# Attention masks added up by TensorE in PSUM from bf16 instead of by GpSimd in SBUF, in a fused attention and mixture-of-experts layer

## The chip, the cores and the metric

The kernel runs on one core of one Trainium2 chip. The metric is device time in microseconds (us). Before the change three runs took 227.43, 227.53 and 228.11 us, with a median of 227.53. Engine names are those of the profile: PE is TensorE's matmul side and PEld its weight loads, DVE is VectorE, ACT is ScalarE, POOL is GpSimd, SP is SyncE, and SPq and POOLq are the streams in which they issue DMAs.

## The reference

The input is 4 sequences (B) of 256 tokens (S) of 256 features (D), 1024 tokens in all. The layer has two halves:

```python
qp = ctx @ Wq.T + bq; kp = ctx @ Wk.T + bk             # 64 features (H)
scores = (qp @ kp.T) / 8 * layernorm(x)                # 256 x 256 for each sequence
scores = where(attn_mask | key_padding_mask, -inf, scores)
x = x + softmax(scores)
z = layernorm(x)
x = x + mixture_of_64_experts(z, top 4) + two_shared_experts(z)
```

The attention mask is one 256 x 256 array of booleans for all sequences; the key mask has one row of 256 booleans for each sequence. The kernel stands in for "minus infinity" by adding -1e30 for each mask that is set.

## The kernel before, in words

The 1024 tokens are 8 tiles of 128 tokens (NT), two (TPB) for each sequence, so sequence b owns tiles 2b and 2b+1. Every engine has its own program written out by hand, and the engines wait for each other by counting semaphores; nothing is reordered by a planner. An engine runs its own instructions strictly in the order of its program, so that order is what matters around the change.

**SP** issues the loads one after the other: the projection inputs (`proj`, L254), x of sequence 0 (L255), the key mask (L256, read four times 256 bytes but broadcast to all 128 partitions, 128 KB), the attention mask (L257, 64 KB), x of the other sequences (L259), router data, the shared experts and then the weights of the experts.

**POOL** first fills constants (L303 to L318) and counts them in `const_ok`. Then for each sequence it computes the reciprocal deviation of the first layer norm (L333) and, one sequence behind, `add_masks` (L326): it adds the scaled attention mask `aneg` and the scaled key mask `kneg`, both f32 in SBUF, into `mb`, a 128 x 512 tile for each sequence, and counts them in `mask_ok`. After the fourth comes an iota of 128 x 1024 (L338), and later the deviations of the second layer norm (L344).

**ACT** copies the projections out of PSUM into `qkT` (L416), two blocks of 512 tokens with two instructions each; between the blocks it scales the attention mask into `aneg` (L413). Then come the centred x (`qc`, L422), the exponentials (L437), and the second normalisation (L428).

**DVE** runs the statistics of x (`stats`, L539 to L544), the scaling of the key mask into `kneg` (L600, between the statistics of sequences 0 and 1), then `scores(b)`: L557 multiplies the scores in PSUM by `qc` into `sc`, L563 (two instructions for each sequence, one for each tile) adds `mb` and takes the maximum of each row, and L567 negates the maxima. `finish(b)` (L573 to L590) waits for the exponentials and makes the softmax, the sum with x and the new statistics. The order is: statistics of 0 to 3, scores(0), scores(1), finish(0), scores(2), finish(1), scores(3), finish(2), finish(3).

**PE** runs two projection matmuls into PSUM banks 0 and 1 (L893), then the scores of the four sequences into banks 4 to 7 (L899): two f32 matmuls for each sequence, each of which shows as two records in the trace, so four records for each sequence and 16 in all. Then it waits for the constants and transposes the normalised z of each sequence through banks 0 to 3 (L939). Router logits, the task network, the ranking of the choices and the experts follow.

Two lines tell what DVE waits for before the mask is used:

```python
dve.wait_ge(score_x, b + 1)
dve.wait_ge(mask_ok, 2 + b)
```

The program text, as far as the change touches it:

Of the kernel before, what the change touches and what calls it, by code (L numbers as in the profile page):

```python
# [20 lines left out]
U8 = mybir.dt.uint8  # L21
# [38 lines left out]
def build_xattn_moe(nc, x, proj, amask, kmask, router, task, b2, rbias, shared, wgu, wd, out):  # L60
# [3 lines left out]
    with ExitStack() as ctx:  # L64
# [3 lines left out]
        def sem(name):  # L68
            return ctx.enter_context(nc.semaphore(name))
# [17 lines left out]
        kmask_sb = sb("kmask_sb", [P, B * S], U8)  # L87
# [7 lines left out]
        mb = hsh[:, 2:4, :].rearrange("p a (b s) -> p a b s", b=B)  # L95
# [3 lines left out]
        kneg = z[:, 0:B, :].rearrange("p b t -> p (b t)")  # L99
        aneg = z[:, B:B + TPB, :]  # L100
# [11 lines left out]
        ones_bf = sb("ones_bf", [P, P], BF16)  # L112
        tri = sb("tri", [P, P], BF16)
# [70 lines left out]
        const_ok, warm_ok, aneg_ok, mask_ok = sem("const_ok"), sem("warm_ok"), sem("aneg_ok"), sem("mask_ok")  # L184
# [68 lines left out]
        def _(sp):  # L253
            sp.dma_start(proj_sb[0:H, :], proj).then_inc(ld_proj, 16)  # L254
            sp.dma_start(xs[:, 0:TPB, :], x_rows(x, 0)).then_inc(ld_x[0], 16)  # L255
            sp.dma_start(kmask_sb[:, :], kmask.partition_broadcast(P)).then_inc(ld_kmask, 16)  # L256
# [44 lines left out]
        def _(pool):  # L301
# [4 lines left out]
            g.memset(ones_bf[:, :], 1.0).then_inc(const_ok, 1)  # L306
            g.iota(lanes[:, :, :], [[1, P], [0, GJ]], base=0, channel_multiplier=0, allow_small_or_imprecise_dtypes=True).then_inc(const_ok, 1)
# [3 lines left out]
            pool.wait_ge(const_ok, 3)  # L311
# [5 lines left out]
            pool.wait_ge(const_ok, 8)  # L317
# [3 lines left out]
            def add_masks(b):  # L321

                if b == 0:
                    pool.wait_ge(aneg_ok, 1)
                    pool.wait_ge(mask_ok, 1)
                g.tensor_tensor(mb[:, :, b, :], aneg, kneg[:, b * S:(b + 1) * S].unsqueeze(1).broadcast_to([P, TPB, S]),  # L326
                                ALU.add).then_inc(mask_ok, 1)

            for b in range(B):
                t = slice(TPB * b, TPB * (b + 1))  # L330

                pool.wait_ge(var1, b + 1)
                g.tensor_tensor(rstd1[:, t], veps[:, 0, t], mhalf[:, t], ALU.pow).then_inc(rstd1_ok, 1)  # L333

                if b >= 1:
                    add_masks(b - 1)
            add_masks(B - 1)
# [68 lines left out]
        def _(act):  # L406
            a = nc.scalar

            for blk in range(2):
                if blk == 1:  # L410

                    act.wait_ge(ld_mask, 16)
                    a.activation(aneg, amask_sb[:, :, :], ACT.Identity, scale=-BIG).then_inc(aneg_ok, 1)  # L413
                act.wait_ge(proj_ps, blk + 1)
                for w in range(2):
                    a.activation(qkT[0:H, w, blk * 512:(blk + 1) * 512], pb[blk][w * H:(w + 1) * H, :], ACT.Identity,  # L416
                                 bias=proj_sb[0:H, N + 2 * H + w:N + 2 * H + w + 1]).then_inc(qk_sb, 1)
# [109 lines left out]
        def _(dve):  # L527
# [23 lines left out]
            def scores(b):  # L551
                sl = sc[:, b % 2, :, :]
                dve.wait_ge(score_ps, b + 1)
                dve.wait_ge(qc_ok, TPB * (b + 1))
                if b >= 2:
                    dve.wait_ge(x1_ok, TPB * (b - 1))
                v.scalar_tensor_tensor(sl, pb[4 + b][:, :].rearrange("p (c t) -> p c t", c=TPB), float(H) ** -0.5,  # L557
                                       qc[:, TPB * b:TPB * (b + 1), :], ALU.mult, ALU.mult).then_inc(score_x, 1)
                dve.wait_ge(score_x, b + 1)
                dve.wait_ge(mask_ok, 2 + b)  # L560
                for c in range(TPB):
                    i = TPB * b + c
                    v.tensor_tensor_reduce(sc[:, b % 2, c, :], sc[:, b % 2, c, :], mb[:, c, b, :], 1.0, SENTINEL,  # L563
                                           ALU.add, ALU.max, smax[:, i:i + 1]).then_inc(score_m, 1)
                t = slice(TPB * b, TPB * (b + 1))
                dve.wait_ge(score_m, TPB * (b + 1))
                v.tensor_scalar(nmax[:, t], smax[:, t], -1.0, None, ALU.mult).then_inc(nmax_ok, 1)  # L567
# [30 lines left out]

            dve.wait_ge(ld_kmask, 16)
            v.tensor_scalar(kneg[:, :], kmask_sb[:, :], -BIG, None, ALU.mult).then_inc(mask_ok, 1)  # L600
# [10 lines left out]
            for b in range(2, B):  # L611
                scores(b)
                if b == 2:
                    dve.wait_ge(mask_ok, 1 + B)
                shift2(b - 2)
                finish(b - 1)
# [272 lines left out]
        def _(pe):  # L889
# [281 lines left out]
```

## Time and profile before

| | |
|---|---|
| median of three runs | 227.53 us |
| the profiled execution: device time, and its span | 228.99 us, 227.2 us |
| its mean granted TensorE clock | 0.943 of full |
| PE busy | 179.3 us (79% of the span) |
| DVE busy | 131.8 us (58%) |
| POOL busy | 111.4 us (49%) |
| ACT busy | 85.8 us (38%) |
| the chain that ended last, by engine | PE 44%; DVE 16%; issue 14%; ACT 8%; POOL 7%; DMA 5% |
| the four mask sums on POOL (L326) | 5.4 us busy, 9.1 to 16.0 us of the span |

Busy time is the time in which an engine has an instruction in flight. The chain is followed back from the last instruction: at each step to what released it, or to the instruction ahead of it on its own engine. "Issue" is time in which an engine waited for nothing that the profile shows. The attention is the first 33 us of the span; the routing ends near 62 us and the experts fill most of the rest.

### The profile page before, as it was taken

Reading aid. Unit: us, or ns where it says so; the run is one execution under the profiler, and the core shown is the slowest. Engines: PE = TensorE matmul, PEld = TensorE weight load, DVE = VectorE, ACT = ScalarE, POOL = GpSimd, SP = SyncE. Lnnn points to the kernel's source line nnn. Section 1 sums busy time; section 2 is a strip of 40 time slices with the busy share of each in tenths; the row PEclk is TensorE's granted clock in tenths of the full one; section 3 lists DMA queues with packets and bytes.
Section 4 is the critical chain, followed back from the end, with each engine's and each line's share of the span. In section 5 each row is a group of like instructions: output and inputs, shape, how many; then the busy total and the mean of one; then the engine's idle time right before and its main releaser. Section 6 shows DMA issues by size and latency. Waiting matters only on the chain.

```text
span 227.2 us, 4118 instructions
## 1 busy us (share of the span) xinstructions
PE 179.3 (79%) x964; PEld 125.8 (55%) x965; DVE 131.8 (58%) x528; ACT 85.8 (38%) x270; POOL 111.4 (49%) x121
## 2 busy tenths in 40 slices
PE   1970489998899999988969768788997979979600
PEld 0540378545267877766759646666773448437400
DVE  2999941757957658687776525554450260196451
ACT  2736695145136644354345424444452210120000
POOL 6692120010774455645656535556500777577750
PEclk9999999998559999999999999999999999999675
DMA  6999999990223434433523233333322233335342
GB/s 147 308 374 348 349 368 365 371 350 15 64 83 97 120 94 130 149 119 105 151 88 118 66 89 100 107 100 95 92 92 92 77 97 106 92 106 147 118 115 69
DMA packets 29825, 34.50 MB, mean 152 GB/s; under 512 B 4248, under 2 KB 27561, under 8 KB 29680
## 3 DMA queue, kind: packets, MB, share of 16 engines
q1 hardware_dynamic: 25392, 25.90, 34.7%
q0 software_dynamic: 4416, 8.41, 13.6%
q8 instruction: 7, 0.11, 0.3%
q14 instruction: 10, 0.08, 0.1%
HBM read 27.99 MB, written 9.96 MB: 167 GB/s over the span
## 4 chain that ended last, share of the span: by engine, by line
PE 44%; DVE 16%; issue 14%; ACT 8%; POOL 7%; DMA 5%; another core or an unknown queue 2%; ACTq 1%; POOLq 1%; DVEq 0%; SPq 0%
PE pb L1086 10%; PE pb L1050 8%; POOL z L394 7%; PE pb L1017 5%; PE pb L1054 5%; PE pb L928 3%; PE pb L1073 3%; PE pb L987 3%; DMA z<-y_slots,slot_i 2%; DVE xs L864 2%; DMA proj_sb<-in_proj 2%; ACT hsh L422 2%; DVE xgT L810 2%; PE pb L1075 2%
## 5 line engine op out<-in xcount | busy, mean ns | idle before, releaser
L362 POOL DMA_INDIRECT xg<-z_rows,tok x32 | 33.0, 1032 | 32.4 <-PE pb L1017 13.9
L394 POOL DMA_INDIRECT z<-y_slots,slot_i x32 | 32.6, 1018 | 23.2 <-DMA y_slots<-ysb 12.5
L374 POOL DMA_INDIRECT xg<-z_rows,tok_now x28 | 28.0, 1000 | 23.1 <-DVE tok_now L812 12.4
L1086 PE MATMUL pb<-wd_sb,hT 128*128 128x256 f32 (+1 forms) x120 | 37.8, 398 | 0.0
L810 DVE COPY xgT<-pb 128x256 f32<-128x256 f32 x60 | 25.3, 423 | 20.7 <-PE pb L1017 14.4
L928 PE MATMUL pb<-zT,shared_sb 128*128 128x512 f32 x64 | 32.3, 659 | 0.7 <-ACT ysb L518 0.7
L499 ACT ACTIVATE sg<-pb 128x64 f32<-128x64 f32 x60 | 13.5, 224 | 42.0 <-PE pb L1050 23.2
L518 ACT ACTIVATE ysb<-pb 128x256 f32<-128x256 f32 x60 | 23.1, 385 | 13.9 <-PE pb L1086 9.2
L1017 PEld LDWEIGHTS pb<-ident,xg 128*128 128x128 f32 x120 | 22.6, 198 | 8.7 <-issue 5.3
L1017 PE MATMUL pb<-ident,xg 128*128 128x128 f32 x120 | 25.3, 294 | 2.1 <-issue 1.4
L1050 PE MATMUL pb<-wgu_sb,xgT 128*64 128x128 f32 x256 | 22.4, 299 | 0.3 <-DVE xgT L810 0.2
L864 DVE SCALAR_TENSOR_TENSOR xs<-z,wgt,xs 128x256 f32<-128x256 f32 x32 | 15.5, 483 | 11.0 <-DMA z<-y_slots,slot_i 9.1
L1054 PE MATMUL pb<-wgu_sb,xgT 128*128 x112 | 18.2, 285 | 4.5 <-DVE xgT L810 4.0
L928 PEld LDWEIGHTS pb<-zT,shared_sb 128*128 128x128 f32 x64 | 12.8, 207 | 15.4 <-issue 15.3
L1086 PEld LDWEIGHTS pb<-wd_sb,hT 128*128 128x128 f32 x120 | 19.7, 204 | 2.1 <-issue 0.8
L1122 PE MATMUL pb<-shared_sb,hsh 128*128 128x256 f32 x64 | 16.3, 415 | 4.9 <-DVE xs L871 2.0
L824 DVE TENSOR_TENSOR hh<-sg,pb 64x64 f32<-64x64 f32 x64 | 13.8, 216 | 10.1 <-ACT sg L499 6.2
L829 DVE SCALAR_TENSOR_TENSOR hh<-sg,parity,pb 128x64 f32<-128x64 f32 x56 | 13.2, 277 | 10.6 <-issue 6.8
L1054 PEld LDWEIGHTS pb<-wgu_sb,xgT 128*128 128x128 f32 x112 | 14.8, 192 | 6.6 <-issue 6.2
L508 ACT ACTIVATE hT<-pb 128x128 f32<-128x128 f32 x60 | 16.5, 276 | 4.4 <-PE pb L1075 2.6
L1122 PEld LDWEIGHTS pb<-shared_sb,hsh 128*128 128x128 f32 x64 | 13.0, 207 | 8.8 <-DVE xs L871 2.4
L469 ACT ACTIVATE qkT<-pb 128x512 f32<-128x512 f32 x8 | 4.8, 597 | 33.6 <-PE pb L928 28.0
(166 smaller groups left out, 242.5 us busy)
## 6 DMA issues: line engine op xcount, KB each, us to landing
wgu_sb<-in_wgu SPq DMA_DIRECT2D x8, 1024.0 KB, 10.6
y_slots<-ysb SPq DMA_DIRECT2D x60, 128.0 KB
wd_sb<-in_wd SPq DMA_DIRECT2D x4, 1024.0 KB, 12.0
shared_sb<-in_shared SPq DMA_DIRECT2D x1, 1536.0 KB, 8.4
xs<-in_x SPq DMA_DIRECT2D x4, 256.0 KB, 4.1
z_rows<-z SPq DMA_DIRECT2D x4, 256.0 KB, 9.3
out<-xs SPq DMA_DIRECT2D x8, 128.0 KB
xg<-z_rows,tok POOLq DMA_INDIRECT x32
```

The source lines that it names most:

```text
L362: g.indirect_dma_start(xg[:, n, :], None, z_dram, bass.IndirectOffsetOnAxis(ap=tok[:, t:t + 1], axis=0), bounds_check=N - 1, oob_is_err=Fa ...
L374: g.indirect_dma_start(xg[:, n, :], None, z_dram, bass.IndirectOffsetOnAxis(ap=tok_now[:, n:n + 1], axis=0), bounds_check=N - 1, oob_is_er ...
L394: g.indirect_dma_start(z[:, j % NC, :].bitcast(I32), None, y_dram, bass.IndirectOffsetOnAxis(ap=slot_i[:, 0, j:j + 1].bitcast(U32), axis=0 ...
L518: a.activation(ysb[:, n, :], pb[4 + m % 2][:, 0:D], ACT.Identity).then_inc(y_sb, 1)
L810: v.tensor_copy(xgT[:, n, :, :], pb[n][:, 0:D].rearrange("p (c n) -> p c n", c=DC)).then_inc(xT_sb, 1)
L864: v.scalar_tensor_tensor(xs[:, i, :], z[:, j % NC, :], wgt[:, j:j + 1], xs[:, i, :], ALU.mult, ALU.add).then_inc(mixed, 1)
L928: ins = t.matmul(pb[2 * (n % 2) + g][:, :], sgu_sb[:, i, g, h, hc * P:(hc + 1) * P], zT[:, h, blk * 512:(blk + 1) * 512], start=(h == 0), ...
L1017: ins = t.transpose(pb[n][:, h * P:(h + 1) * P], xg[:, m, h::DC], ident[:, :])
L1050: ins = t.matmul(pb[2 + n][h, 0:2 * F], xgT[:, n, c, h], wgu_sb[:, 2 * q + g, c, :], start=(c == 0), stop=(c == DC - 1))
L1054: ins = t.matmul(pb[2 + n][:, 0:2 * F], xgT[:, n, h, :], wgu_sb[:, bass.ds(gu_of[k], 1), h, :].rearrange("p o f -> p (o f)"), start=(h == ...
L1086: t.matmul(pb[4 + n][:, 0:D], hT[:, n, :], wd_sb[:, q, :] if pair else wd_sb[:, bass.ds(d_of[k], 1), :].rearrange("p o d -> p (o d)"), sta ...
L1122: ins = t.matmul(pb[4 + i % 4][:, 0:D], hsh[:, q, i * P:(i + 1) * P], sd_sb[:, q, :], start=(q == 0), stop=(q == NSH * DC - 1))
```

## The change: what it does, and the diff

The sum of the two masks is made by PE in PSUM. ACT scales both masks by -1e30 into bf16 tiles: `km_bf`, four rows of 256, as its very first instruction, and `am_bf`, 128 x 512, where `aneg` was made. PE multiplies the bf16 identity by `am_bf` and adds a second matmul whose four-row stationary operand picks row b of `km_bf` and repeats it on all partitions. The sum of sequence b goes into PSUM bank b, and DVE's L563 reads it from there. PE's order becomes scores(0), scores(1), masks(0), scores(2), scores(3), masks(1), masks(2), masks(3). POOL no longer adds masks but fills one more constant, `ident_bf`. DVE no longer scales the key mask. The key mask is loaded as four rows (1 KB), and that load now stands ahead of the load of x of sequence 0.

```diff
-        kmask_sb = sb("kmask_sb", [P, B * S], U8)
+        kmask_sb = sb("kmask_sb", [B, S], U8)
+        am_bf = sb("am_bf", [P, TPB, S], BF16)
+        km_bf = sb("km_bf", [B, S], BF16)
+        ident_bf = sb("ident_bf", [P, P], BF16)
...
             sp.dma_start(proj_sb[0:H, :], proj).then_inc(ld_proj, 16)
+            sp.dma_start(kmask_sb[:, :], kmask).then_inc(ld_kmask, 16)
             sp.dma_start(xs[:, 0:TPB, :], x_rows(x, 0)).then_inc(ld_x[0], 16)
-            sp.dma_start(kmask_sb[:, :], kmask.partition_broadcast(P)).then_inc(ld_kmask, 16)
             sp.dma_start(amask_sb[:, :, :], amask.rearrange("(c p) t -> p c t", p=P)).then_inc(ld_mask, 16)
...
+            g.memset(ident_bf[:, :], 0.0).then_inc(const_ok, 1)
+            g.affine_select(out=ident_bf[:, :], in_=ident_bf[:, :], compare_op=ALU.not_equal, fill=1.0, base=0,
+                            pattern=[[-1, P]], channel_multiplier=1).then_inc(const_ok, 1)
...
-                g.tensor_tensor(mb[:, :, b, :], aneg, kneg[:, b * S:(b + 1) * S].unsqueeze(1).broadcast_to([P, TPB, S]),
-                                ALU.add).then_inc(mask_ok, 1)
...
+            act.wait_ge(ld_kmask, 16)
+            a.activation(km_bf[:, :], kmask_sb[:, :], ACT.Identity, scale=-BIG).then_inc(mask_bf, 1)
             for blk in range(2):
                 if blk == 1:
                     act.wait_ge(ld_mask, 16)
-                    a.activation(aneg, amask_sb[:, :, :], ACT.Identity, scale=-BIG).then_inc(aneg_ok, 1)
+                    a.activation(am_bf[:, :, :], amask_sb[:, :, :], ACT.Identity, scale=-BIG).then_inc(mask_bf, 1)
...
-                dve.wait_ge(mask_ok, 2 + b)
+                dve.wait_ge(mask_ps, b + 1)
                 for c in range(TPB):
                     i = TPB * b + c
-                    v.tensor_tensor_reduce(sc[:, b % 2, c, :], sc[:, b % 2, c, :], mb[:, c, b, :], 1.0, SENTINEL,
+                    v.tensor_tensor_reduce(sc[:, b % 2, c, :], sc[:, b % 2, c, :], pb[b][:, c * S:(c + 1) * S], 1.0, SENTINEL,
                                            ALU.add, ALU.max, smax[:, i:i + 1]).then_inc(score_m, 1)
...
-            dve.wait_ge(ld_kmask, 16)
-            v.tensor_scalar(kneg[:, :], kmask_sb[:, :], -BIG, None, ALU.mult).then_inc(mask_ok, 1)
...
-            for b in range(B):
+            def scores(b):
                 pe.wait_ge(qk_sb, 2 * (b // 2 + 1))
...
-            pe.wait_ge(const_ok, 9)
+            def masks(b):
+                t.matmul(pb[b][:, :], ident_bf[:, :], am_bf[:, :, :].rearrange("p c s -> p (c s)"),
+                         start=True, stop=False, skip_group_check=True)
+                t.matmul(pb[b][:, :].rearrange("p (c s) -> p c s", c=TPB), ident_bf[0:B, b:b + 1].broadcast_to([B, P]),
+                         km_bf[:, :].unsqueeze(1).broadcast_to([B, TPB, S]), start=False, stop=True,
+                         skip_group_check=True).then_inc(mask_ps, 1)
+            scores(0)
+            scores(1)
+            pe.wait_ge(const_ok, 11)
+            pe.wait_ge(mask_bf, 2)
+            masks(0)
+            scores(2)
+            scores(3)
+            for b in range(1, B):
+                masks(b)
```

## Rows read from the trace of the kernel before

**Rows 1.** Chain that ended last, 0 to 40 us: start us, us, what.

```profile
0.82 4.01 DMA proj_sb<-in_proj
...
33.53 1.13 PE pb L939 x4
```

**Rows 2.** Timeline of DVE, 5.5 to 22.1 us: start us, us, engine, line, operation.

```profile
6.59 0.69 DVE L600 TENSOR_SCALAR z<-kmask_sb 128x1024 f32<-128x1024 uint8 x1
...
9.34 1.05 DVE L544 TENSOR_SCALAR veps<-mv 128x2 f32<-128x2 f32 x1
...
13.05 0.42 DVE L563 CUSTOM_DVE_ANT_0 sc<-sc,hsh 128x256 f32<-128x256 f32 x1
...
13.40 1.48 DVE L563 CUSTOM_DVE_ANT_0 sc<-sc,hsh 128x256 f32<-128x256 f32 x1
...
14.92 1.10 DVE L567 TENSOR_SCALAR nmax<-smax 128x2 f32<-128x2 f32 x1
...
16.72 0.43 DVE L563 CUSTOM_DVE_ANT_0 sc<-sc,hsh 128x256 f32<-128x256 f32 x1
...
18.00 0.17 DVE L575 RECIPROCAL rinv<-skeep 128x2 f32<-128x2 f32 x1
...
20.11 0.69 DVE L557 SCALAR_TENSOR_TENSOR sc<-pb,hsh 128x512 f32<-128x512 f32 x1
20.83 0.43 DVE L563 CUSTOM_DVE_ANT_0 sc<-sc,hsh 128x256 f32<-128x256 f32 x1
...
21.65 0.17 DVE L567 TENSOR_SCALAR nmax<-smax 128x2 f32<-128x2 f32 x1
...
22.00 0.17 DVE L575 RECIPROCAL rinv<-skeep 128x2 f32<-128x2 f32 x1
```

**Rows 3.** Timeline of POOL, 8 to 16 us.

```profile
9.10 1.26 POOL L326 TENSOR_TENSOR hsh<-z 128x512 f32<-128x512 f32 x1
...
13.17 2.83 POOL L326 TENSOR_TENSOR hsh<-z 128x512 f32<-128x512 f32 x2
```

**Rows 4.** Timeline of ACT, 8 to 12.3 us.

```profile
8.28 0.62 ACT L413 ACTIVATE z<-amask_sb 128x512 f32<-128x512 uint8 x1
...
10.22 2.06 ACT L422 ACTIVATE hsh<-xs,nmr,rstd 128x256 f32<-128x256 f32 x4
```

**Rows 5.** Line L899: duration ns min/median/max, then first and last start us.

```profile
L899 PE MATMUL pb<-qkT x16: 627/627/767, 8.5 to 15.0; 64*128 64x256 f32 x16
```

**Rows 6.** Timeline of PE, 41.5 to 52 us; x counts records.

```profile
41.91 3.78 PE L928 MATMUL pb<-zT,shared_sb 128*128 128x512 f32 x4
45.62 0.60 PE L967 MATMUL pb<-e_step,ones_bf 1*128 1x512 bf16 x1
46.16 0.61 PE L970 MATMUL pb<-chosen,tri 128*128 128x512 bf16 x1
46.56 1.58 PE L972 MATMUL pb<-chosen,ones_bf 128*128 128x448 bf16 x7
...
48.63 3.70 PE L928 MATMUL pb<-zT,shared_sb 128*128 128x512 f32 x8
```

**Rows 7.** Stretches: us, PE, PEld, DVE, ACT, POOL busy (x), PEclk, DMA share, GB/s.

```profile
42.00:50.00 8.00, 8.00 (x24) 3.31 (x25) 5.75 (x38) 2.37 (x4) 1.04 (x1) 1.00 1.09 371
50.00:60.00 10.00, 9.13 (x45) 4.55 (x43) 8.33 (x39) 3.63 (x10) 2.23 (x2) 0.74 0.16 52
```

**Rows 8.** SP's DMA issues, and the DMA table's KB each and us to landing.

```profile
1.45 0.57 SPq L255 DMA_DIRECT2D xs<-in_x  x1
...
kmask_sb<-in_kmask SPq DMA_DIRECT2D x1, 128.0 KB, 3.9
```

**Rows 9.** Lines L563, L871, L579: duration ns min/median/max, first and last start us.

```profile
L563 DVE CUSTOM_DVE_ANT_0 sc<-sc,hsh x8: 419/424/1478, 13.0 to 25.2; 128x256 f32<-128x256 f32 x8
...
L871 DVE TENSOR_TENSOR xs<-pb,xs x8: 412/418/425, 201.0 to 221.6; 128x256 f32<-128x256 f32 x8
...
L579 DVE SCALAR_TENSOR_TENSOR xs<-sc,rinv,xs x8: 479/482/485, 18.2 to 29.8; 128x256 f32<-128x256 f32 x8
```

More of the change, by code:

```diff
@@ L94, in build_xattn_moe @@
         qc = hsh[:, 0:2, :].rearrange("p a n -> p (a n)").rearrange("p (i d) -> p i d", d=D)
-        mb = hsh[:, 2:4, :].rearrange("p a (b s) -> p a b s", b=B)
         qkT = sb("qkT", [P, 2, N])
@@ L98, in build_xattn_moe @@
         sc = sb("sc", [P, 2, TPB, S])
-        kneg = z[:, 0:B, :].rearrange("p b t -> p (b t)")
-        aneg = z[:, B:B + TPB, :]
         xg = sb("xg", [P, XB, D])
@@ L183, in build_xattn_moe @@
         step_ok = sem("step_ok")
-        const_ok, warm_ok, aneg_ok, mask_ok = sem("const_ok"), sem("warm_ok"), sem("aneg_ok"), sem("mask_ok")
+        const_ok, warm_ok, mask_bf, mask_ps = sem("const_ok"), sem("warm_ok"), sem("mask_bf"), sem("mask_ps")
         proj_ps, qk_sb = sem("proj_ps"), sem("qk_sb")
@@ L309, in _ @@
             g.iota(e_step[:, :], [[STEP, E]], base=0, channel_multiplier=0, allow_small_or_imprecise_dtypes=True).then_inc(step_ok, 1)
-            pool.wait_ge(const_ok, 3)
+            pool.wait_ge(const_ok, 4)
+            g.affine_select(out=ident_bf[:, :], in_=ident_bf[:, :], compare_op=ALU.not_equal, fill=1.0, base=0,
+                            pattern=[[-1, P]], channel_multiplier=1).then_inc(const_ok, 1)
             g.affine_select(out=ident[:, :], in_=ident[:, :], compare_op=ALU.not_equal, fill=1.0, base=0,
@@ L316, in _ @@
             g.memset(tri_less[:, :], float(P)).then_inc(const_ok, 1)
-            pool.wait_ge(const_ok, 8)
+            pool.wait_ge(const_ok, 10)
             g.affine_select(out=tri_less[:, :], in_=tri_less[:, :], compare_op=ALU.is_gt, fill=0.0, base=0,
                             pattern=[[1, E]], channel_multiplier=-1).then_inc(const_ok, 1)
[L321 to L325, printed above, removed]
-                g.tensor_tensor(mb[:, :, b, :], aneg, kneg[:, b * S:(b + 1) * S].unsqueeze(1).broadcast_to([P, TPB, S]),
-                                ALU.add).then_inc(mask_ok, 1)
             for b in range(B):
@@ L333, in _ @@
                 g.tensor_tensor(rstd1[:, t], veps[:, 0, t], mhalf[:, t], ALU.pow).then_inc(rstd1_ok, 1)
-                if b >= 1:
-                    add_masks(b - 1)
-            add_masks(B - 1)
             g.iota(pair_lanes[:, :, :], [[STEP, 2], [1, HB], [0, GJ]], base=0, channel_multiplier=0,
@@ L612, in _ @@
                 scores(b)
-                if b == 2:
-                    dve.wait_ge(mask_ok, 1 + B)
                 shift2(b - 2)
@@ L1153 @@
         "amask": mask_SxS2_bk1,
-        "kmask": mask_BxS2_bf0.reshape(B * S),
+        "kmask": mask_BxS2_bf0,
         "router": np.concatenate([by_feature(L0_ffn_Wr.T).reshape(P, -1), by_feature(L0_ffn_te_W1.T).reshape(P, -1),
```

## The prediction, made before the changed kernel had run

> **What bounds the kernel now.** I read the page first and then the chain of waits. The attention, where the whole change lies, ends where PE transposes the last z at 33.53 us [rows 1]; behind it come the router, the ranking and the experts, each fed by the one before. So whatever moves that point moves the end, one for one, unless something later gives it back. What has to be found is which wait ends last between 5 and 33 us. For that I read the timelines of DVE, POOL, ACT and PE side by side.
>
> DVE has four instructions that are far too long for what they do. The one on 128 x 2 numbers at 9.34 takes 1.05 us, and a like one stands at 11.36; the second L563 of sequence 0 takes 1.48 us where the first took 0.42; the negation at 14.92 takes 1.10 us where the same one in a quiet stretch takes 0.17 (at 21.65) [rows 2]. Each ends when a mask sum of POOL ends: 9.10 + 1.26 = 10.36, 13.17 + 2.83 / 2 = 14.6 and 13.17 + 2.83 = 16.0 [rows 3], the middle one with L563's own time still behind it. So POOL's sums hold up DVE, and DVE is what the chain follows from 12.3 us to 28 us. DVE issues without a gap from the score product of sequence 1 on, and its pattern from L575 of finish(0) at 18.00 [rows 2] repeats every 4 us. L575 is therefore my marker: the shift at L575 is the shift of the end of the attention.
>
> **The change part by part.**
>
> *What the removal gives.* Without L600 (0.69 us) and the two stalls of some 0.9 us, DVE is done with the statistics well before 11 us instead of at 12.33. It then waits for ACT's first two centred tiles, half of the row of four that starts at 10.22 and takes 2.06, so until 11.25 [rows 4]. From the quiet pattern of sequence 2, L557 to L563 is 20.83 - 20.11 = 0.72, L563 to L567 is 0.82 and L563 to L575 is 22.00 - 20.83 = 1.17 [rows 2]. With a mask that is simply there, L563 of sequence 0 would start at 11.97 and L575 near 15 us, three microseconds early. The same L563 to L575 distance was 18.00 - 16.72 = 1.28 in the disturbed pattern, so 0.11 goes there too.
>
> *What the new matmuls cost, and where.* The mask of sequence b now comes from PE, whose score records start at 8.5 and 15.0, 6.5 / 15 = 0.433 us apart [rows 5]; one sequence has four, 1.73 us. PE is busy without a gap from 8.5 to 15.6, so every matmul put among them delays the ones behind. The nearest rows to a mask are the two 512-column bf16 matmuls at 45.62 and 46.16, which like the new pair accumulate into one bank and follow an f32 matmul. From start to start they take 0.54 and 0.40 us, 0.94 together, and the second ends 0.54 + 0.61 = 1.15 after the first starts [rows 6].
> - scores(0) and (1) end on PE at 8.5 + 8 x 0.433 = 11.97. masks(0) starts there, and its sum can be read at 11.97 + 1.15 = 13.12.
> - scores(2) and (3) run from 11.97 + 0.94 = 12.91 to 12.91 + 3.47 = 16.38.
> - masks(1) starts at 16.38, and its sum can be read at 17.53; with the 0.02 that DVE takes to start, L563 of sequence 1 starts at 17.55.
>
> DVE for its part would be ready much earlier. L563 of sequence 0 starts at 13.14 (before: 13.05), L567 follows at 13.96, L557 of sequence 1 near 14.1, and its L563 could start at 14.85. It then waits 2.7 us for PE, and since finish(0) stands behind it in DVE's order, the exponentials of sequence 0, ready near 15.2, are not used either. L575 comes at 17.55 + 1.17 = 18.72 against 18.00: 0.72 us later. masks(2) and (3) follow within 2 us, long before DVE's next L563, and cost nothing: PE has no other work there until the first z is ready.
>
> *How fast the clock is there.* The PEclk column says 1.00 for 42 to 50 us, yet the same L928 form comes as four records in 3.78 us at 41.91 and as eight in 3.70 us at 48.63 [rows 6, 7]: the lower level (1.2 GHz) first, the upper one later, under one reading of the column. The score records, 0.433 us for 256 columns against 0.46 for 512 in the fast row, are at the lower level. I price the masks at it. At the upper one a pair would take 0.47, both masks ahead of sequence 1 together 0.94 less, and L575 would come 0.22 earlier than before. From above, two matmuls that don't overlap at all take 2 x 0.61 = 1.22 instead of 0.94, 0.56 more for the two pairs: L575 is 1.28 later.
>
> *DVE's operand in PSUM.* No row has this form of L563 with the mask in PSUM. The nearest is L871, also two operands of 128 x 256 with one in PSUM: 418 ns against L563's 424. From the other side, L579 with both in SBUF takes 482 [rows 9], so forms of this size differ by up to 0.06 us. On the path are the two of each of sequences 1 to 3, six in all, so between -0.04 and +0.38 us. I take 0, by L871. The Trainium skill speaks against the change here: its page "VectorE: DVE Perf Modes", section on the TRN2 errata, gives 58 cycles at 0.96 GHz as the fixed part from SBUF and 120 from PSUM. By that rule, an estimate, each L563 grows by 0.065 us, six by 0.39, and the time would be 228.5. This trace does not agree for its own two-operand forms: 418 ns with PSUM is no more than 424 without.
>
> *The moved load and what it passes.* On SP the 1 KB key mask goes ahead of x of sequence 0, which was issued at 1.45 and is now issued some 0.45 later; the loads behind are where they were. DVE starts its statistics some 0.45 later, but it has over a microsecond to spare before 11.25. The projection inputs, which release PE at 0.82 + 4.01 = 4.83 [rows 1], share the DMA engines with x for less long. That can bring them between 0 and 0.3 us forward and everything on PE with them; I take 0.1. The key mask landed 3.9 us after its issue [rows 8], so it is there near 5.35. Scaling it takes ACT at most the 0.62 of the attention mask [rows 4], and ACT is idle until the projections at 7.0: hidden, with 1 us of cover. If that cover fails, all of PE's scores start later by what is missing. am_bf costs what aneg cost. POOL's extra memset and select fall into its idle time ahead of the first deviation, and its iota moves to about 11.3 to 13.2, beside DVE's wait.
>
> *The sum.* 0.72 from L575, 0 for the PSUM operand, -0.1 from the projection inputs: +0.6 us. The profiled execution took 228.99 us (span 227.2), 1.46 over the median, and the granted clock fell in it between 50 and 60 us [rows 7]; the durations I use are all ahead of that, so the shift is laid on the median: 227.53 + 0.6 = 228.1.
>
> **Rivals.**
> 1. *PE is faster than I price it, and the change gains.* Should the upper clock be granted from masks(0) on, scores(2) and (3) take 1.73 instead of 3.47 us from 12.91, masks(1) can be read near 15.2, and L575 comes at 16.4: 1.6 us earlier, 1.7 with the projection inputs. That is 225.8. The point from which it decides is a mask of sequence 1 readable before 16.7. For it: the clock did rise under bf16 work near 48 us [rows 6]. Against: PE was busy from 4.9 to 15.6 us without it. A smaller form, masks alone cheaper, ends near 227.2.
> 2. *The PSUM operand does cost*, up to 0.06 us on each of six: 228.5. Against: L871.
> 3. *Nothing is left of it at the end.* A shift of 0.6 us falls into the stretch where the granted clock is 0.74 in the mean [rows 7], and a stage there could come out shorter or longer by as much; or the two masks cost just what DVE's stalls did. 227.5.
> 4. *The change doesn't free DVE*, because POOL's deviations and iota still hold it up: worth nothing at sequence 0, since DVE waits for PE until 13.1 anyway; a form of the forecast.
>
> **How the numbers follow.** My forecast (PE's mask of sequence 1 is late, 227.2 to 228.9 with its bounds) has 0.47, rival 1 0.18, rival 2 0.12, rival 3 0.23. A measurement tells 0.3% from no change, which is 0.68 us, so 226.85 to 228.21. The forecast lies inside it with half its weight, rival 2 beyond it and rival 3 inside. Faster: 0.18. Slower: 0.12 and about 0.24 of the forecast's: 0.36. Same: 0.46. The range 226.4 to 229.0 takes in the forecast with all its bounds and the weaker half of rival 1.
>
> **What would show it.** The DVE timeline after should have no 1 us instruction on 128 x 2 numbers; an idle time of some 2.5 us ahead of the first L563 of sequence 1, released by PE's masks; that L563 at 17.4 to 17.6, and L575 near 18.6. PE's mask pairs should take 0.9 us each. The forecast is wrong if masks(1) is readable before 16.7 (faster), if L563 takes 0.48 instead of 0.42 (slower), or if the transposes of the last z are late by 0.6 and the end is not.

## The result, and the profile after

The changed kernel took 232.38 us (median of 10 runs, 230.91 to 234.66) where the kernel before took 227.50 (10 runs, 226.46 to 229.24). The ratio is 1.021, with a 95% interval of 1.017 to 1.025. So it is 4.9 us slower: the sign of the forecast sum, at eight times its size, and 3.4 us beyond the upper end of the range. (Ratios here leave out executions that are over 1.5% above the fastest of their kernel; in the table of the experiments a second ratio, of the means over all executions, stands beside them.)

The page of the kernel after, its span, busy times, granted clock and chain:

```profile
span 231.0 us, 4131 instructions
...
PE 183.0 (79%) x972; PEld 125.8 (54%) x973; DVE 127.4 (55%) x527; ACT 86.4 (37%) x271; POOL 105.2 (46%) x119
...
PEclk9999999998559999999999999999999999999755
...
PE 53%; DVE 15%; issue 11%; POOL 6%; DMA 6%; ACT 4%; POOLq 1%; another core or an unknown queue 0%; DVEq 0%; SPq 0%; ACTq 0%
```

The profiled execution took 232.75 us, its span is 231.0 against 227.2 before. It lies 0.4 us over its median, that of before lay 1.5 us over its own. So the traces can show 3.8 of the 4.9 us; the other 1.1 is the luck of which executions were profiled.

DVE's timeline of the kernel after, 8 to 24 us (start us, us, engine, line, operation, and in brackets the idle time before it and who ended it). L556 is the L563 of before, L560 its L567, L568 its L575:

```profile
9.55 0.17 DVE L537 TENSOR_SCALAR veps<-mv 128x2 f32<-128x2 f32 x1
...
13.46 0.42 DVE L556 CUSTOM_DVE_ANT_0 sc<-sc,pb 128x256 f32<-128x256 f32 x1 [1.35 <-PE pb L895]
...
14.26 0.17 DVE L560 TENSOR_SCALAR nmax<-smax 128x2 f32<-128x2 f32 x1
...
18.23 0.42 DVE L556 CUSTOM_DVE_ANT_0 sc<-sc,pb 128x256 f32<-128x256 f32 x1 [3.14 <-PE pb L895]
...
19.38 0.17 DVE L568 RECIPROCAL rinv<-skeep 128x2 f32<-128x2 f32 x1
```

The long instructions of [rows 2] are gone: 0.17 instead of 1.05 us at 9.55, 0.17 instead of 1.10 at 14.26, and L556 takes 0.42 with its mask in PSUM, as it did with both operands in SBUF. But ahead of the first L556 of sequence 1 DVE now waits 3.14 us, and L568 starts at 19.38 instead of 18.00. The view of the waits, 5 to 34 us (engine, tile, line, whom it waited for: us in total, times, longest us), has it in one line:

```profile
DVE sc L556 <- PE pb L895: 4.5, 2, 3.1
```

What DVE waits for is in PE's timeline of the kernel after (L887 scores, L893 and L895 the two matmuls of a mask, L944 the z transposes):

```profile
8.46 3.76 PE L887 MATMUL pb<-qkT 64*128 64x256 f32 x8
12.15 0.61 PE L893 MATMUL pb<-am_bf,ident_bf 128*128 128x512 bf16 x1
...
13.23 3.78 PE L887 MATMUL pb<-qkT 64*128 64x256 f32 x8
16.94 0.61 PE L893 MATMUL pb<-am_bf,ident_bf 128*128 128x512 bf16 x1
...
34.88 1.13 PE L944 MATMUL pb<-ident,z 128*128 128x128 f32 x4 [0.50 <-ACT z L421]
```

masks(1) starts at 16.94 and DVE can read its sum at 18.21. Behind L568 the attention has its old period of 4.0 us, so the lateness goes through: the last z transposes start at 34.88 against 33.53 [rows 1], 1.35 us later. That is the first loss.

The second is 140 us behind the change, where the code is the same. After the routed experts' last output (ysb) PE computes the last six units of the shared experts: three, four shared outputs (L1122), then three more and four more outputs. ACT's timeline there, of before (L518 writes the last ysb, L469 is the activation of a shared unit):

```profile
172.72 0.38 ACT L518 ACTIVATE ysb<-pb 128x256 f32<-128x256 f32 x1 [0.20 <-PE pb L1086]
...
183.93 0.60 ACT L469 ACTIVATE qkT<-pb 128x512 f32<-128x512 f32 x1 [2.84 <-issue]
196.62 0.60 ACT L469 ACTIVATE qkT<-pb 128x512 f32<-128x512 f32 x1 [12.10 <-PE pb L928]
```

and of after (the same two are L511 and L462):

```profile
173.47 0.38 ACT L511 ACTIVATE ysb<-pb 128x256 f32<-128x256 f32 x1 [0.20 <-PE pb L1091]
...
184.68 0.60 ACT L462 ACTIVATE qkT<-pb 128x512 f32<-128x512 f32 x1 [2.84 <-PE pb L933]
200.24 0.60 ACT L462 ACTIVATE qkT<-pb 128x512 f32<-128x512 f32 x1 [14.96 <-PE pb L933]
```

From the last ysb to the next-to-last of these rows it is 11.21 us in both. Then ACT waits 12.10 us for PE in the one and 14.96 in the other. From the last ysb to the last instruction that adds a choice, at 222.17 before and 225.38 after, it is 49.45 us before and 51.91 after: 2.46 us. With the 1.35 at the front this makes the 3.8 by which the spans differ, since what is left cancels: from the last z to the last ysb the kernel after is 0.6 us shorter, behind the last choice 0.6 longer. The clock is no rival for this loss: the granted clock is 1.00 from 172 to 210 us in both traces. What PE does meanwhile, before:

```profile
185.30 7.17 PE L1122 MATMUL pb<-shared_sb,hsh 128*128 128x256 f32 x32 [1.41 <-DVE hsh L794]
192.31 10.46 PE L928 MATMUL pb<-zT,shared_sb 128*128 128x512 f32 x24
```

and after:

```profile
186.10 7.17 PE L1127 MATMUL pb<-shared_sb,hsh 128*128 128x256 f32 x32 [1.47 <-DVE hsh L782]
193.12 7.03 PE L933 MATMUL pb<-zT,shared_sb 128*128 128x512 f32 x16
201.61 3.70 PE L933 MATMUL pb<-zT,shared_sb 128*128 128x512 f32 x8 [1.46 <-DVE hsh L782]
```

L1122 (L1127 after) takes 7.17 us in both, and the next unit, L928 (L933), begins 0.8 us apart, as the two kernels are at this point. Each unit is eight of these records. Before, PE runs on over all 24; after, it halts behind 16. That halt is a consequence: the third unit waits for DVE's L782, and that for ACT's late activation. What comes first is the signal of the first unit, for which ACT waits: it is 2.9 us later, on top of the 0.75 carried along, though PE's records start only 0.8 later. The ends of PE's records are modelled, so these rows can't say what PE did in between. And they are one execution of each kernel: in a second trace of the kernel before (r_before, below) PE halts behind 16 records too, so the 2.46 us are not the size of the loss, only the place to look at. What also differs is a row of the DMA queues. Their table has a queue that brings instructions (q8: packets, MB, share of the engines). Of before, 177.5 to 181 us:

```profile
q8 instruction: 1, 0.02, 1.7%
```

and of after, 174 to 177.5:

```profile
q8 instruction: 1, 0.02, 1.6%
```

It is the last block of code that PE fetches: at 179.5 us before, 6.7 after the last ysb and inside the shared units; at 175.2 after, 1.8 after the last ysb. That the blocks are PE's is read from their number: q8 has seven in the traces of before and after, and eight in those of e_tiny128 and e_tiny136, where PE's program is longer by just about one.

### The profile page after: what moved, and what is told of

Same layout as the page of the kernel before. It is cut to its first block, busy times and chain, and to the rows that moved or that the text cites. A ratio compares the mean times of both kernels' runs of the same rounds, so it can differ in the third digit from the quotient of the medians.

```text
span 231.0 us, 4131 instructions
## 1 busy us (share of the span) xinstructions
PE 183.0 (79%) x972; PEld 125.8 (54%) x973; DVE 127.4 (55%) x527; ACT 86.4 (37%) x271; POOL 105.2 (46%) x119
## 4 chain that ended last, share of the span: by engine, by line
PE 53%; DVE 15%; issue 11%; POOL 6%; DMA 6%; ACT 4%; POOLq 1%; another core or an unknown queue 0%; DVEq 0%; SPq 0%; ACTq 0%
PE pb L1091 10%; PE pb L1055 9%; PE pb L1059 6%; PE pb L1022 6%; POOL z L385 6%; PE pb L933 3%; PE pb L887 3%; PE pb L1078 3%; DVE xs L852 3%; DMA z<-y_slots,slot_i 2%; PE pb L992 2%; PE pb L1080 2%; DMA proj_sb<-in_proj 2%; PE pb L881 2%; DMA y_slots<-ysb 1%
## 5 line engine op out<-in xcount | busy, mean ns | idle before, releaser
L353 POOL DMA_INDIRECT xg<-z_rows,tok x32 | 32.5, 1014 | 33.8 <-PE pb L1022 12.8
L933 PE MATMUL pb<-zT,shared_sb 128*128 128x512 f32 x64 | 32.5, 660 | 2.1 <-DVE hsh L782 1.5
L511 ACT ACTIVATE ysb<-pb 128x256 f32<-128x256 f32 x60 | 23.1, 384 | 14.0 <-PE pb L1091 10.7
L933 PEld LDWEIGHTS pb<-zT,shared_sb 128*128 128x128 f32 x64 | 12.7, 206 | 17.3 <-issue 14.8
L1127 PE MATMUL pb<-shared_sb,hsh 128*128 128x256 f32 x64 | 15.5, 399 | 6.2 <-DVE hsh L782 4.1
L462 ACT ACTIVATE qkT<-pb 128x512 f32<-128x512 f32 x8 | 4.8, 597 | 35.4 <-PE pb L933 35.4
L1127 PEld LDWEIGHTS pb<-shared_sb,hsh 128*128 128x128 f32 x64 | 12.3, 196 | 9.8 <-DVE hsh L782 5.7
```

Of the source, the lines that this page charges most:

```text
L353: g.indirect_dma_start(xg[:, n, :], None, z_dram, bass.IndirectOffsetOnAxis(ap=tok[:, t:t + 1], axis=0), bounds_check=N - 1, oob_is_err=Fa ...
L511: a.activation(ysb[:, n, :], pb[4 + m % 2][:, 0:D], ACT.Identity).then_inc(y_sb, 1)
L933: ins = t.matmul(pb[2 * (n % 2) + g][:, :], sgu_sb[:, i, g, h, hc * P:(hc + 1) * P], zT[:, h, blk * 512:(blk + 1) * 512], start=(h == 0), ...
L1127: ins = t.matmul(pb[4 + i % 4][:, 0:D], hsh[:, q, i * P:(i + 1) * P], sd_sb[:, q, :], start=(q == 0), stop=(q == NSH * DC - 1))
```

## The experiments

All kernels are measured beside the kernel before on the same chip, 12 executions of most (6 of r_after and e_after_t32, 9 of e_order, one of r_before). Its median was 227.5 on the chip of the result and 231.2, 230.7, 231.0 and 227.9 on those of the four groups below, so only ratios are compared. Front is the shift of the last z transposes against before's first trace, fetch is the start of PE's last code fetch after the last ysb, stretch is last ysb to last choice (before: 6.7 and 49.45), all from one trace each. (e_early_t32, e_after_t32 and e_inter_t32 fetch one more block, 58 us after the last ysb and behind the last choice; the column leaves it out.) The front carries a scatter of its own: PE's first matmul, which waits for the projection inputs, starts between 4.55 and 5.08 us from trace to trace, with no order by kernel. From the last z to the last ysb the traces take 135.1 to 141.6 us, a spread wider than either loss, so only ratios can say what a kernel costs.

| kernel | ratio (95%) | ratio, all executions | front us | fetch us | stretch us |
|---|---|---|---|---|---|
| r_after | 1.0151 (1.009 to 1.021) | 1.0150 | +1.01 | +1.8 | 53.24 |
| e_early | 1.0026 (0.998 to 1.007) | 1.0045 | -1.57 | +1.6 | 53.27 |
| e_pad | 1.0077 (1.004 to 1.011) | 1.0078 | -0.13 | +1.6 | 52.40 |
| e_one_mm | 1.0107 (1.007 to 1.015) | 1.0103 | +0.18 | +1.6 | 52.65 |
| r_before | one run | | 0.00 | +6.8 | 51.18 |
| e_tiny8 | 1.0088 (1.005 to 1.013) | 1.0079 | -0.10 | +1.6 | 52.61 |
| e_tiny40 | 1.0016 (0.998 to 1.005) | 1.0009 | +0.03 | -1.7 | 51.32 |
| e_early_t32 | 0.9986 (0.995 to 1.002) | 0.9988 | -1.43 | -2.1 | 51.44 |
| e_after_t32 | 1.0110 (1.006 to 1.016) | 1.0118 | +1.23 | -2.1 | 51.34 |
| e_order | 1.0087 (1.005 to 1.013) | 1.0083 | -1.24 | +1.7 | 53.14 |
| e_order_t32 | 0.9963 (0.992 to 1.000) | 0.9990 | -1.57 | -1.7 | 51.34 |
| e_tiny24 | 1.0037 (1.000 to 1.007) | 1.0023 | -0.24 | +1.5 | 53.20 |
| e_tiny128 | 0.9977 (0.993 to 1.002) | 1.0004 | -0.20 | +7.2 | 49.45 |
| e_tiny136 | 1.0094 (1.004 to 1.015) | 1.0115 | -0.04 | +2.2 | 52.42 |
| e_tiny8_end | 1.0005 (0.997 to 1.004) | 0.9972 | +0.09 | +6.9 | 49.44 |
| e_inter_t32 | 0.9875 (0.981 to 0.994) | 0.9960 | -1.96 | -2.1 | 51.72 |

**First group: is it PE's order, PE's extra work, or both?** r_after is the changed kernel again, the measure for the others.

> The changed kernel once more, for a second trace. In its first trace the attention ended 1.35 us later than before (the last z's transposes at 34.88 against 33.53), and the median was 4.9 us up, so about 3.5 us were lost behind the attention. One place is seen: between the first four and the last three groups of the shared experts' matmuls, PE's signals came up to 3.5 us later than its records end. Theory A (the loss behind is a fixed property of the changed program, as the place of its instructions): the same place shows the same delay again, and the time is 232 to 233. Theory B (chance of one execution): the delay is not there, and the time is still 232, so the loss stands elsewhere.

It is slower here by 1.5%, not 2.1; the intervals overlap. The place shows the delay again (a stretch of 53.24 us), as theory A has it. Its front is 0.34 us less late than in the first trace, and PE's first matmul is 0.34 us earlier (4.55 against 4.89). e_early brings masks(1) ahead of scores(2):

```diff
             masks(0)
+            pe.wait_ge(qk_sb, 4)
+            masks(1)
             scores(2)
             scores(3)
-            for b in range(1, B):
+            for b in range(2, B):
                 masks(b)
```

> PE's order is changed: masks(1) stands ahead of scores(2), directly behind masks(0). The mask of sequence 1 is then readable at about 14.4 us instead of 18.2; DVE's first L563 of sequence 1 starts right behind its score product, at 15.1, and the reciprocal of finish(0) comes at 16.3, that is 3.1 us earlier than in the changed kernel and 1.7 earlier than before. If the wait for masks(1) is the whole front part of the loss, the last transposes are at 31.8. Theory A (the loss behind the attention goes with the changed PE program): 227.5 - 1.7 + 3.5 = 229.3 us. Theory B (the loss behind comes from the moment at which the attention ends): anything from 225.8 up, and no delay at the same place of the tail.

PE's timeline of e_early:

```profile
12.14 0.61 PE L893 MATMUL pb<-am_bf,ident_bf 128*128 128x512 bf16 x1
12.69 0.60 PE L895 MATMUL pb<-km_bf,ident_bf 4*128 4x512 bf16 x1
13.22 0.61 PE L893 MATMUL pb<-am_bf,ident_bf 128*128 128x512 bf16 x1
...
14.29 3.78 PE L887 MATMUL pb<-qkT 64*128 64x256 f32 x8
```

and DVE's:

```profile
13.45 0.42 DVE L556 CUSTOM_DVE_ANT_0 sc<-sc,pb 128x256 f32<-128x256 f32 x1 [1.34 <-PE pb L895]
...
15.12 0.42 DVE L556 CUSTOM_DVE_ANT_0 sc<-sc,pb 128x256 f32<-128x256 f32 x1
...
16.26 0.17 DVE L568 RECIPROCAL rinv<-skeep 128x2 f32<-128x2 f32 x1
```

The wait of 3.14 us is gone, L568 starts at 16.26, and the last z is 2.6 us earlier than in r_after's trace. The time falls by 1.25% (2.9 us): the first loss is the place of masks(1) in PE's order. But e_early ends the attention 1.6 us earlier than before and is still not faster. Something else costs it 2 us, less than the 3.5 of theory A.

e_one_mm leaves out the second matmul of each mask, so that the key mask is not added:

```diff
-                         start=True, stop=False, skip_group_check=True)
-                t.matmul(pb[b][:, :].rearrange("p (c s) -> p c s", c=TPB), ident_bf[0:B, b:b + 1].broadcast_to([B, P]),
-                         km_bf[:, :].unsqueeze(1).broadcast_to([B, TPB, S]), start=False, stop=True,
-                         skip_group_check=True).then_inc(mask_ps, 1)
+                         start=True, stop=True, skip_group_check=True).then_inc(mask_ps, 1)
```

> The changed kernel without the second matmul of each mask, so the key mask is left out of the sum (km_bf is still made). masks(0) takes 0.54 instead of 1.08 us, and masks(1) is readable near 17.1 instead of 18.2 us: the reciprocal of finish(0) comes at 18.3, 1.1 earlier than in the changed kernel and 0.3 later than before. Theory A: 232.4 - 1.1 = 231.3 us. Theory B: between 227.8 and 231.3.

DVE's timeline of e_one_mm:

```profile
12.83 0.42 DVE L556 CUSTOM_DVE_ANT_0 sc<-sc,pb 128x256 f32<-128x256 f32 x1 [0.81 <-PE pb L893]
...
17.07 0.42 DVE L556 CUSTOM_DVE_ANT_0 sc<-sc,pb 128x256 f32<-128x256 f32 x1 [2.60 <-PE pb L893]
...
18.21 0.17 DVE L568 RECIPROCAL rinv<-skeep 128x2 f32<-128x2 f32 x1
```

Two matmuls fewer ahead of sequence 1 bring L568 forward by 1.17 us, from 19.38 to 18.21, which is 0.54 for each and 0.09 for the rest. (PE's first matmul is itself 0.09 earlier in this trace.) The time stays 1.1% over before with nearly the whole front loss gone; theory A had 1.7%.

e_pad is the kernel before with eight 512-column bf16 matmuls whose results nobody reads, placed where the masks' stand:

```diff
+            def pad(b):
+                for _ in range(2):
+                    t.matmul(pb[b][:, :].rearrange("p (a n) -> p a n", a=4), ones_bf[:, :],
+                             ones_bf[:, :].unsqueeze(1).broadcast_to([P, 4, P]), start=True, stop=True,
+                             skip_group_check=True)
+
             for b in range(B):
+                if b == 2:
+                    pe.wait_ge(const_ok, 9)
+                    pad(0)
...
-            pe.wait_ge(const_ok, 9)
+            for b in range(1, B):
+                pad(b)
```

> The kernel before, masks still added by POOL, with eight extra bf16 matmuls of 128 x 512 (constants, results read by nobody) on PE at the places of the new mask matmuls. PE works as long as in the changed kernel, but DVE waits for none of it; sequence 1's scores are not delayed, those of 2 and 3 are needed only from 20 us on. Front: no change. Theory A (the loss behind goes with the longer PE program): about 231 us. Theory B (it goes with the timing): 227.5 us, within 0.5.

Its attention ends where before's does (front -0.13), and it is 0.8% slower all the same. So a second loss needs no mask at all, only PE's eight matmuls; it is half of what theory A had.

**Second group: their work or their number?** e_tiny8 and e_tiny40 put eight and forty one-column matmuls behind the scores of the kernel before (forty took 1.23 us, while PE has nothing else to do), e_early_t32 puts 32 between masks(2) and masks(3) of e_early, which with its eight makes forty as well. Nothing in the kernel reads what these matmuls write:

```diff
             pe.wait_ge(const_ok, 9)
+            for _ in range(8):
+                t.matmul(pb[0][:, 0:1], ones_bf[:, :], ones_bf[:, 0:1], start=True, stop=True, skip_group_check=True)
```

r_before is the kernel before, unchanged.

> The kernel before, for a trace from this chip. In the four traces with more instructions on PE the step of DVE from the eighth to the ninth choice added at the end (190 to 203 us) takes 12 to 13 us, because PE's signals come 3 to 4 us after its records end; in the first trace of before it took 9.5. Theory A (it goes with the number of PE's instructions): 9.5 us here too. Theory B (it goes with the chip or the execution): 12 us or more here too.

> The kernel before with eight extra matmuls of one column (128 x 1 bf16) on PE behind the scores, where PE is idle: as many instructions as the masks add, but hardly any time. Theory A (the place of PE's instructions, moved by the extra ones): as in e_pad, 1.5 to 2 us above before. Theory B (PE's extra busy time): no change, within 0.7 us.

> The same with forty such matmuls, still inside PE's idle time of 7.5 us. Theory A: the delay in the tail and the fetches of instructions move again, so the time differs from that of e_tiny8, by up to 3 us either way. Theory B: no change against before, within 0.7 us.

> e_early (masks(1) ahead of scores(2)) with 32 such matmuls between masks(2) and masks(3), which nobody waits for. Forty instructions pairs more than before in all, as in e_tiny40, and the front is 1.6 us earlier than before. Theory A: e_tiny40's time less 1.6 us. Theory B: e_early's time, 0.3% over before.

Eight instructions of one column cost 0.9%, as much as eight of 512 (e_pad 0.8%), and forty cost nothing. It is not work; what is left is where PE's later instructions lie. r_before warns of single traces. ACT's timeline and PE's of it:

```profile
199.29 1.08 ACT L469 ACTIVATE qkT<-pb 128x512 f32<-128x512 f32 x2 [14.46 <-remote]
```

```profile
192.62 7.03 PE L928 MATMUL pb<-zT,shared_sb 128*128 128x512 f32 x16
```

This is the kernel before, with its last fetch in the same place as in the 49.45 (+6.8), and yet ACT waits 14.46 us instead of 12.10 and the tail takes 51.18. DVE's step from the eighth to the ninth choice takes 11.95 us here (188.58 to 200.53), which is theory B's 12 and not theory A's 9.5: part of the delay comes and goes by the execution. Against this trace the tail of after is 0.7 us longer, not 2.46. The size of the second loss is therefore taken from the ratios.

**Third group: does it hold with the masks in?** e_after_t32 puts the 32 into the changed kernel; e_order interleaves scores and masks, e_order_t32 the same with 32; e_tiny24 is the kernel before with 24.

```diff
             scores(0)
-            scores(1)
...
             masks(0)
+            scores(1)
+            pe.wait_ge(qk_sb, 4)
+            masks(1)
             scores(2)
             scores(3)
-            for b in range(1, B):
-                masks(b)
+            masks(2)
+            masks(3)
```

> The changed kernel with 32 matmuls of one column between masks(2) and masks(3); no mask is later for any waiter, the front is that of the changed kernel (1.3 us late). Theory A (the rest of the loss hangs on where PE's instructions stand, and 40 more pairs is a good place, as e_tiny40 showed against e_tiny8): before + 1.3 + 0.3, so 0.6 to 0.8% above before and 2 us under the changed kernel. Theory B (the rest of the loss comes from the masks themselves): 1.5% to 2% above before, as the changed kernel.

> The changed kernel with each of the first two masks directly behind its own scores: scores(0), masks(0), scores(1), masks(1), scores(2), scores(3), masks(2), masks(3). masks(0) is readable at 11.4 us, masks(1) still at 14.4. DVE's first L563 of sequence 0 follows its score product at 12.1, that of sequence 1 starts at 14.4, and the reciprocal of finish(0) comes at 15.6: 2.4 us earlier than before. Theory A: 2.4 less 2 for the tail, so 0.2% under before. Theory B: 1% under before.

> e_order with 32 matmuls of one column between masks(2) and masks(3). Theory A: 2.4 us less 0.3, so 0.9% under before, the best of all. Theory B: as e_order.

> The kernel before with 24 matmuls of one column behind the scores, between e_tiny8 (0.88% above before) and e_tiny40 (0.16%). Theory A: between the two or on one of them, with the last fetch of PE's instructions before the end of the expert loop if it is as fast as e_tiny40. Theory B: no change.

e_after_t32 keeps the front loss and is 1.1% slower, between its two theories (0.6 to 0.8% and 1.5 to 2%); its tail is 51.34. e_order_t32 is 0.4% under before where theory A had 0.9%, and the end of its interval is no change. e_order's front was to gain more than e_early's and gained less. DVE's timeline of e_order shows why:

```profile
15.99 0.17 DVE L568 RECIPROCAL rinv<-skeep 128x2 f32<-128x2 f32 x1
...
19.63 0.42 DVE L556 CUSTOM_DVE_ANT_0 sc<-sc,pb 128x256 f32<-128x256 f32 x1 [0.84 <-PE pb L895]
```

Sequence 1 is earlier (15.99), but masks(2) still stands behind scores(3), as in e_early, and sequence 2, which now comes sooner, waits 0.84 us for it: the same fault one sequence later. e_tiny24 falls between the two kinds by its time (1.0037, or 1.0023 over all), though its fetch (+1.5) and its tail (53.20) are those of the slower kind. That is a miss for the theory, or noise.

**Fourth group: is it the place against the code fetches?** Then one whole fetch more (128 pairs of weight load and matmul) must restore the time of before, 136 must be like 8, and eight behind everything else must cost nothing. The same insertion with 128 and 136, and for e_tiny8_end:

```diff
                     shared_out(i)
+            for _ in range(8):
+                t.matmul(pb[3][:, 0:1], ones_bf[:, :], ones_bf[:, 0:1], start=True, stop=True, skip_group_check=True)
```

> The kernel before with 128 matmuls of one column behind the scores, still in PE's idle time of 7.5 us (forty took 1.2 us). PE's instructions come in by fetches of 16 KB, and 128 pairs of 64 bytes are just one such fetch. Theory A (position against the fetches decides): the last fetch comes 6.7 us after the end of the expert loop as in before, the stretch from the last expert's output to the last choice takes 51.2 us, and the time is that of before within 0.3%. Theory C (every extra instruction costs): slower than e_tiny8.

> The same with 136, eight more than one fetch. Theory A: as e_tiny8, the last fetch 1.6 us after the end of the loop, the last stretch 52.4 to 53.3 us, and 0.5% to 1% above before, although it differs from e_tiny128 by 0.3 us of PE's idle time. Theory C: as e_tiny128.

> The eight matmuls of e_tiny8, but as the very last instructions of PE's program, behind all that anybody waits for. No other instruction moves. Theory A: the last fetch 6.7 us after the loop, the last stretch 51.2 us, no change against before. Theory C (their number or PE's program length decides): as e_tiny8, 0.9% above.

The queue that brings instructions, and ACT's timeline, of e_tiny128 (window 177.5 to 181 us):

```profile
q8 instruction: 1, 0.02, 1.7%
```

```profile
182.40 0.60 ACT L469 ACTIVATE qkT<-pb 128x512 f32<-128x512 f32 x1 [2.84 <-issue]
195.09 0.60 ACT L469 ACTIVATE qkT<-pb 128x512 f32<-128x512 f32 x1 [12.09 <-PE pb L930]
```

of e_tiny136 (window 171.5 to 174 us):

```profile
q8 instruction: 1, 0.02, 3.3%
```

```profile
181.42 0.60 ACT L469 ACTIVATE qkT<-pb 128x512 f32<-128x512 f32 x1 [2.84 <-PE pb L930]
197.70 0.60 ACT L469 ACTIVATE qkT<-pb 128x512 f32<-128x512 f32 x1 [15.69 <-remote]
```

and ACT's timeline of e_tiny8_end:

```profile
179.97 0.60 ACT L469 ACTIVATE qkT<-pb 128x512 f32<-128x512 f32 x1 [2.84 <-issue]
192.66 0.60 ACT L469 ACTIVATE qkT<-pb 128x512 f32<-128x512 f32 x1 [12.09 <-PE pb L928]
```

All three came out as the place against the fetches has it. With 128 the fetch is 7.2 us behind the last ysb, ACT waits 12.09 and the tail is 49.45, as in the first trace of before; with 136 the fetch is at +2.2, ACT waits 15.69 and 0.9% is lost; eight at the end change nothing. The Trainium skill, "Runtime: NRT & Kernel Launch", section on instruction fetch mechanics, has instructions refilled in 16 KiB blocks of 256, and the cost of crossing a block "mostly hidden". The 0.02 MB of the row and the period of 128 pairs agree with the first. On the second these runs can't decide: what is not hidden here is the place of the instructions, worth 0.9% in e_tiny8 and e_tiny136, and whether the crossing is what costs that is open.

e_inter_t32 puts every mask right behind its own scores, and 32 one-column matmuls ahead of masks(3):

```diff
+            scores(1)
+            pe.wait_ge(qk_sb, 4)
+            masks(1)
             scores(2)
+            masks(2)
             scores(3)
-            for b in range(1, B):
-                masks(b)
+            for _ in range(32):
+                t.matmul(pb[3][:, 0:1], ones_bf[:, :], ones_bf[:, 0:1], start=True, stop=True, skip_group_check=True)
+            masks(3)
```

> The changed kernel with every mask directly behind its own scores and 32 one-column matmuls ahead of masks(3). masks(2) is readable at 17.7 instead of 19.6 us as in e_order, so DVE does not wait for it. Front: the last transposes 2.1 us earlier than before. Theory A: 2.1 less 0.2, so 0.8% under before, faster than both kernels.

PE's timeline of e_inter_t32:

```profile
10.56 0.61 PE L893 MATMUL pb<-am_bf,ident_bf 128*128 128x512 bf16 x1
...
13.64 0.61 PE L893 MATMUL pb<-am_bf,ident_bf 128*128 128x512 bf16 x1
...
16.72 0.61 PE L893 MATMUL pb<-am_bf,ident_bf 128*128 128x512 bf16 x1
...
19.80 1.01 PE L910 MATMUL pb<-ones_bf 128*128 128x1 bf16 x32
```

and DVE's:

```profile
14.94 0.42 DVE L556 CUSTOM_DVE_ANT_0 sc<-sc,pb 128x256 f32<-128x256 f32 x1 [0.50 <-PE pb L895]
...
16.08 0.17 DVE L568 RECIPROCAL rinv<-skeep 128x2 f32<-128x2 f32 x1
...
18.91 0.42 DVE L556 CUSTOM_DVE_ANT_0 sc<-sc,pb 128x256 f32<-128x256 f32 x1
```

No sequence waits more than 0.5 us for its mask, and the attention ends 1.96 us earlier than before. The ratio to before is 0.9875, but it rests on the 3 executions of 12 that lie within 1.5% of the fastest one. Over all twelve the means have 0.9960 (0.991 to 1.001). Against the changed kernel it is some 2% faster (0.996 beside 1.015); that it beats the kernel before is not settled.

**What the groups say together.** Eight kernels have the last fetch 1.5 to 2.2 us behind the last ysb (after is a ninth, with 51.91): their stretches are 52.4 to 53.3. Five have it ahead of the last ysb: 51.3 to 51.7. With it at about +7 the stretch is 49.45, 49.45 and 49.44, and once 51.18. Five pairs differ by the filler alone (two of them measured on different chips, each against before), and each time the one with its fetch at +1.5 to +2.2 is slower: r_after to e_after_t32 0.4%, e_early to e_early_t32 0.4%, e_order to e_order_t32 1.2%, e_tiny8 to e_tiny40 0.7%, e_tiny136 to e_tiny128 1.2%, 0.8% in the mean, some 1.8 us. The order of the masks is worth 1.25% in two pairs (r_after to e_early, e_after_t32 to e_early_t32), for 2.6 and 2.7 us in the traces, and 2.9 in both once the starts of PE's first matmul (4.55 and 4.88, 4.76 and 5.03) are taken out. Of the five pairs with a filler, the intervals of the first two overlap widely and those of e_tiny8 and e_tiny40 just touch; e_order with e_order_t32 and e_tiny136 with e_tiny128 lie apart and carry the finding.

Open stays why PE's signals come late there. Only the place of the instructions was varied; the fetch was seen to move with it, but that the fetch itself holds PE up is argued and not shown: r_before has the fetch in the better place and about half of the delay, e_tiny24 has it in the worse place and little loss. A rival that no run touched is the loop with a run-time count (`Fori` in `over_tiles`) that PE leaves just ahead of this stage: its instructions move with the filler too. Open also is a part of the size: the front loss and 0.8% make 1.4%, r_after has 1.5, the chip of the result 2.1, and e_after_t32 is 1.1% slower where its front explains 0.5.

## Why the prediction was wrong, step by step

- *DVE's two stalls go.* Right: 0.17 us each. Rival 4 is out.
- *The mask of sequence 1 is late, because it stands behind masks(0) and two sequences of scores.* Right, and e_early shows it: with masks(1) ahead of them L568 comes 3.1 us earlier.
- *What PE's queue costs.* Too low, in four terms. The scores of one block were priced at 8 x 0.433 = 3.47 us. They start 0.427 apart, but the first of a block takes 0.57 to 0.59 and the mask follows the last by 0.56, so block and change-over take 3.69 (8.46 to 12.15) and 3.71 (13.23 to 16.94). The pair was priced at 0.94 from L967 and L970 [rows 6] and takes 1.08 (12.15 to 13.23), and the second pair can be read 1.27 after its start, not 1.15. Together 0.18 + 0.14 + 0.24 + 0.12 = 0.68 us: masks(1) is readable at 18.21 instead of 17.53, L568 comes at +1.38 instead of +0.72. The upper bound of this term, 1.28, was too low as well, since it left the change-overs out.
- *DVE's operand in PSUM is worth 0.* Right: 0.42 us. Rival 2 is out, and with it the estimate of +0.39 from the Trainium skill, "VectorE: DVE Perf Modes", section on the TRN2 errata: this kernel's rows don't have the added cycles for this form. (The upper bound of 0.38 was a slip: 482 less 424 ns, six times, is 0.35.)
- *The projection inputs come 0.1 us forward.* Not shown: PE waited for them until 4.9 us, as before, and over all traces the start scatters from 4.55 to 5.03 with the changed loads and from 4.66 to 5.08 with the old ones. The key mask was scaled from 4.72 to 5.13 on ACT, hidden as said.
- *The shift at L575 is the shift of the end.* This is the step that failed most. It holds to the end of the attention (1.38 there, 1.35 at the last z). Behind it the text took the code as the same work at the same price, and rival 3 looked for a change in the wrong place (50 to 60 us) and with an open sign. A shift of the front was followed by a second loss in the last 50 us (2.46 us between the first two traces). Eight matmuls added to PE's program, as the change adds them, are enough for a loss of this size whatever they compute: e_tiny8, on the kernel before, is 0.9% slower (2.0 us) without any mask. With the masks in, moving PE's instructions by a filler gives back 0.4% (r_after to e_after_t32, within the noise) to 1.2% (e_order to e_order_t32).
- *Rival 1, the faster clock.* It did not come: the mask matmuls start 0.54 us apart throughout.

So the front came to +1.35 where the sum had +0.6, and a term of about 2 us had no place in the sum. The sign came out as the sum had it; more than half of the measured loss has a cause that the forecast did not have, so that is no success of its mechanism.

## What to carry to other kernels

When work moves to an in-order engine, write down its new order and put each result right behind what it belongs to, since here it was the order and not the amount that cost 1.25%; and price a block of like matmuls with its first and last, not by its inner spacing. A change of PE's instruction count can move the time by nearly 1% a hundred microseconds away: before such a difference is given a reason, run the kernel before with as many one-column matmuls, and once with 128 of them.

## What the runs showed of the hardware that was not expected

- Eight one-column matmuls in PE's program, some 160 us ahead of the place where the traces show a delay, cost 0.9% (e_tiny8), forty and 128 nothing that can be measured, 136 again 0.9%.
- ACT waited 12.09 us for PE in e_tiny128 and 15.69 in e_tiny136, the same code with eight one-column matmuls more, 160 us earlier: where the ends of records are modelled, the waits of the engine behind them are the measurement. The wait varies by execution as well: 12.10 and 14.46 us in two traces of the kernel before.
- In a block of f32 matmuls of 256 columns, 0.427 us apart, the first stands 0.57 to 0.59 ahead of the second, with or without a mask before it, and a bf16 matmul follows the last by 0.56: some 0.3 us for each block beyond its inner spacing.
- POOL's two-operand sums on 128 x 512 held up instructions of DVE on 128 x 2 numbers by 0.9 us [rows 2, 3]; with those sums gone they take 0.17.
